# Reordering the first transfers and the early slots of an attention and mixture-of-experts kernel

### What is the reference?

```python
# x: (16, 512, 128), 16 heads of 8 channels, 8 experts of 256 hidden units
q, k, v = (x @ W.T + b for each of Wq, Wk, Wv), split into heads
scores = where(mask, -inf, q @ k.T * attn_scale)
x = layernorm(x + softmax(scores) @ v @ Wo.T + bo)
probs = softmax(x @ Wg); the two best experts of a token, shares normalised to 1
y = sum over those experts of share * (relu(x @ W1[e] + b1[e]) @ W2[e] + b2[e])
x = layernorm(x + y)
```

### Which lines change?

Six things change. The ones in the key rows of groups 2 and 3 (four transfers on SyncE's queue, behind zeros written by GpSimd and ScalarE) now come with the zeros, as ScalarE's bias, for all eight heads. The bias of the own projection came in eight transfers of one column each on SyncE's queue; it comes in four on ScalarE's, and VectorE picks and sums it. The xT of batch 1 is loaded at the start. `write_stack` writes the two high parts first and the low part last. Batch 1 is projected, split and written in slots 1 and 4 (before: 13 and 16), and its reads lose their floor of slot 18. The loads of w2, x and w1 stand in slot 6 (before: -9 and 2), the splits of the weights from slot 24 (before: 8) at every fifth slot (before: sixth), the token sums in slots 30 and 45 (before: 9 and 35).

```diff
-ZERO_STEPS = (2, 1, 1, GH)
+ZERO_STEPS = (2, 1, GH, GH)
-            put(max(first - UNITS * HEADS + UNITS * GH + 1, 18), "read_stack", gg)
+            put(first - UNITS * HEADS + UNITS * GH + 1, "read_stack", gg)
-    for w, slot in ((1, 13), (0, 16)):
+    for w, slot in ((1, 1), (0, 4)):
         for half in range(2):
             put(slot, "project_own", 1, w, half)
         put(slot, "split_own", 1, w)
         put(slot + 1, "write_stack", 1, w)
-    put(-9, "load_w2")
-    put(2, "load_w1")
+    put(6, "load_w2")
+    put(6, "load_w1")
     for i in range(W_PIECES):
-        put(8 + 6 * i, "split_high", i)
-        put(10 + 6 * i, "split_low", i)
-    put(9, "residual_in", 0)
-    put(35, "residual_in", 1)
+        put(24 + 5 * i, "split_high", i)
+        put(26 + 5 * i, "split_low", i)
+    put(30, "residual_in", 0)
+    put(45, "residual_in", 1)
...
@@ SyncE @@
-            for g in range(NG):
-                for w, column in ((0, BQ), (1, BK)):
-                    sp.dma_start(own_bias[GH * D * g:GH * D * (g + 1), w:w + 1],
-                                 rows[:, :, column + g:column + g + 1], ...)
+            sp.dma_start(xT[:, 1, :], xT_in[1]).then_inc(xT_loaded[1], 16)
             def load_w1():
                 sp.dma_start(x_tok[:, 0], x_in[0]).then_inc(x_loaded[0], 16)
-                sp.dma_start(xT[:, 1, :], xT_in[1]).then_inc(xT_loaded[1], 16)
                 sp.dma_start(w1, w1_in).then_inc(w1_loaded, 16)
                 sp.dma_start(x_tok[:, 1], x_in[1]).then_inc(x_loaded[1], 16)
-            def place_ones():
-                ...
-                for j in range(GH):
-                    at = ROWS * j + SPLIT * D
-                    heads = k_head.rearrange("p (g h) t -> p g h t", h=GH)[at:at + 2, STACKED_GROUPS:NG, j, :]
-                    sp.dma_start(heads.bitcast(F32), high[at:at + 2, KEYS[0], :]...)
             def write_stack(b, w):
-                for s in range(SPLIT):
+                for s in sorted(range(SPLIT), key=lambda s: s == 2 - w):
             def read_stack(n):
-                if n == STACKED_GROUPS:
-                    sp.wait_ge(ones_in, 16 * GH)
-                if b:
+                if not b:
+                    sp.wait_ge(keys_zeroed[g], ZERO_STEPS[g])
+                else:
...
@@ GpSimd @@
-            G.memset(k_head[:, 2 * GH:3 * GH, :].bitcast(F32), 0.0).then_inc(keys_zeroed[2], 1)
-            pool.wait_ge(own_bias_loaded, 16 * 2 * NG)
-            G.tensor_tensor(own_bias[:, 0:1], own_bias[:, 0:1], packed[:, SCALE:SCALE + 1], ALU.mult).then_inc(own_bias_set, 1)
...
@@ ScalarE @@
-            for j in range(GH):
-                A(tiles(k_head[:, 3 * GH + j, :]), ident[...], ACT.Identity, scale=0.0).then_inc(keys_zeroed[3], 1)
+            for g in range(NG):
+                act.dma_start(bias_in[GH * D * g:GH * D * (g + 1), :],
+                              packed_in.rearrange("(j r) c -> j r c", r=ROWS)[:, 0:D, BQ:BQ + 2 * NG])...
+            act.wait_ge(one_rows_set, 1)
+            for h in range(STACKED_GROUPS * GH, HEADS):
+                A(tiles(k_head[:, h, :]), ident[...], ACT.Identity,
+                  bias=one_rows[:, h % GH:h % GH + 1], scale=0.0).then_inc(keys_zeroed[h // GH], 1)
...
@@ VectorE @@
+            V.tensor_reduce(one_rows[:, :], ident...[:, :, SPLIT * D:SPLIT * D + 2], AX.X, ALU.add)
+            V.tensor_reduce(group_of[:, :], ident.rearrange("p (g r) -> p g r", r=ROWS), AX.X, ALU.add)
...
+            dve.wait_ge(own_bias_loaded, 16 * NG)
+            link(V.tensor_tensor(own_in, own_in, group_of..., ALU.mult))
+            link(V.tensor_reduce(own_bias[:, :], own_in, AX.X, ALU.add))
+            V.tensor_scalar(own_bias[:, 0:1], own_bias[:, 0:1], packed[:, SCALE:SCALE + 1], None, ALU.mult)
```

More of the change, by code:

```diff
@@ L214, in moe_attention_kernel @@
         own_bias = sb("own_bias", [P, 2])
+        bias_in = sb("bias_in", [P, 2 * NG])
+        group_of = sb("group_of", [P, NG])
+        one_rows = sb("one_rows", [P, GH])
         wvo = sb("wvo", [P, 2, P])
@@ L294, in moe_attention_kernel @@
         queries_in = [sem(f"queries_in{g}") for g in range(NG)]
-        ones_in = sem("ones_in")
+        one_rows_set = sem("one_rows_set")
         own_bias_loaded = sem("own_bias_loaded")
@@ L468, in _ @@
             sp.dma_start(wvo[:, :, :], wvo_in).then_inc(wvo_loaded, 16)
-            rows = packed_in.rearrange("(j r) c -> j r c", r=ROWS)[:, 0:D, :]
-            for g in range(NG):
-                for w, column in ((0, BQ), (1, BK)):
-                    sp.dma_start(own_bias[GH * D * g:GH * D * (g + 1), w:w + 1],
-                                 rows[:, :, column + g:column + g + 1],
-                                 allow_slow_non_contiguous=True).then_inc(own_bias_loaded, 16)
+            sp.dma_start(xT[:, 1, :], xT_in[1]).then_inc(xT_loaded[1], 16)
             def load_w2():
@@ L494, in place_keys @@
                                      high[r, KEYS[n % len(KEYS)], :].bitcast(F32)).then_inc(keys_in[h], 16)
-            def place_ones():
-                for g in range(STACKED_GROUPS, NG):
-                    sp.wait_ge(keys_zeroed[g], ZERO_STEPS[g])
-                for j in range(GH):
-                    at = ROWS * j + SPLIT * D
-                    heads = k_head.rearrange("p (g h) t -> p g h t", h=GH)[at:at + 2, STACKED_GROUPS:NG, j, :]
-                    sp.dma_start(heads.bitcast(F32), high[at:at + 2, KEYS[0], :].bitcast(F32).unsqueeze(1).broadcast_to(
-                        [2, NG - STACKED_GROUPS, T])).then_inc(ones_in, 16)
             def write_stack(b, w):
-                for s in range(SPLIT):
+                for s in sorted(range(SPLIT), key=lambda s: s == 2 - w):
                     part, ready = ((own_high, own_high_done), (own_low, own_low_done))[int(s == 2 - w)]
@@ L557, in _ @@
                 place_keys(g)
-            place_ones()
             for w in (1, 0):
@@ L604, in _ @@
                               wqk.rearrange("p g w (j r) -> p g w j r", r=ROWS)[:, :, w, :, 0:D]).then_inc(own_copied, 1)
-            pool.wait_ge(packed_loaded, 16)
-            pool.wait_ge(own_bias_loaded, 16 * 2 * NG)
-            G.tensor_tensor(own_bias[:, 0:1], own_bias[:, 0:1], packed[:, SCALE:SCALE + 1], ALU.mult).then_inc(own_bias_set, 1)
             G.memset(q_base[:, 2, :].bitcast(F32), 0.0).then_inc(stack_zeroed, 1)
@@ L949, in _ @@
             A = nc.scalar.activation
-            act.wait_ge(ident_set, 1)
-            for j in range(GH):
-                A(tiles(k_head[:, 3 * GH + j, :]), ident[:, :].unsqueeze(1).broadcast_to([P, NT, P]),
-                  ACT.Identity, scale=0.0).then_inc(keys_zeroed[3], 1)
+            for g in range(NG):
+                act.dma_start(bias_in[GH * D * g:GH * D * (g + 1), :],
+                              packed_in.rearrange("(j r) c -> j r c", r=ROWS)[:, 0:D, BQ:BQ + 2 * NG]).then_inc(own_bias_loaded, 16)
+            act.wait_ge(one_rows_set, 1)
+            for h in range(STACKED_GROUPS * GH, HEADS):
+                A(tiles(k_head[:, h, :]), ident[:, :].unsqueeze(1).broadcast_to([P, NT, P]),
+                  ACT.Identity, bias=one_rows[:, h % GH:h % GH + 1], scale=0.0).then_inc(keys_zeroed[h // GH], 1)
             act.wait_ge(packed_loaded, 16)
@@ L1116, in link @@
                 dve.wait_ge(dve_link, links[0])
-            for heads in (slice(0, 1), slice(1, GH)):
-                V.memset(k_head[:, heads, :].bitcast(F32), 0.0).then_inc(keys_zeroed[0], 1)
+            V.memset(k_head[:, 0, :].bitcast(F32), 0.0).then_inc(keys_zeroed[0], 1)
+            dve.wait_ge(ident_set, 1)
+            V.tensor_reduce(one_rows[:, :], ident.rearrange("p (j r) -> p j r", r=ROWS)[:, :, SPLIT * D:SPLIT * D + 2],
+                            AX.X, ALU.add).then_inc(one_rows_set, 1)
+            V.tensor_reduce(group_of[:, :], ident.rearrange("p (g r) -> p g r", r=ROWS), AX.X, ALU.add)
+            V.memset(k_head[:, 1:GH, :].bitcast(F32), 0.0).then_inc(keys_zeroed[0], 1)
             for e in range(E):
@@ L1127, in _ @@
             ins.then_inc(bias_set, 1)
+            dve.wait_ge(own_bias_loaded, 16 * NG)
+            own_in = bias_in.rearrange("p (w g) -> p w g", w=2)
+            link(V.tensor_tensor(own_in, own_in, group_of[:, :].unsqueeze(1).broadcast_to([P, 2, NG]), ALU.mult))
+            link(V.tensor_reduce(own_bias[:, :], own_in, AX.X, ALU.add))
+            V.tensor_scalar(own_bias[:, 0:1], own_bias[:, 0:1], packed[:, SCALE:SCALE + 1], None, ALU.mult).then_inc(own_bias_set, 1)
             wg = packed[:, WG:WG + E]
@@ L1130, in _ @@
             V.tensor_tensor(wg_r[:, 1, :], wg, wg_r[:, 0, :].bitcast(F32), ALU.subtract).then_inc(wg_set, 1)
-            dve.wait_ge(ident_set, 1)
             V.tensor_copy(ident_r[:, :], ident[:, :]).then_inc(ident_r_set, 1)
```

### What did one profiled run look like?

How to read it: one execution, slowest core, us unless ns; L and a number is a source line. 1 busy time by engine, 2 the same in 40 slices (tenths; PEclk the granted TensorE clock), 3 DMA queues, 4 the chain that set the end, 5 groups by cost and what they waited for, 6 DMA issues and landing times.

```text
span 206.5 us, 3294 instructions; the slowest of 8 cores (198.0 to 206.5 us)
## 1 busy us (share of the span) xinstructions
PE 168.5 (82%) x1019; PEld 113.6 (55%) x1019; DVE 136.1 (66%) x443; ACT 117.8 (57%) x227; POOL 87.7 (42%) x125
## 2 busy tenths in 40 slices
PE   6869846089999998989979799897959994999860
PEld 4558625065555555575764546554836672588530
DVE  3589874034777868678597423199885807989952
ACT  6394730246875858484554677583745536579611
POOL 8757120053772836322214422172742243554421
PEclk9999995558999999999979999999987998599998
DMA  5312754954641201000000000560000049001001
GB/s 100 107 25 56 226 152 130 342 172 123 187 116 39 67 14 52 27 0 0 0 3 0 2 3 3 178 230 0 3 0 0 2 52 351 10 0 51 0 2 51
DMA packets 8713, 14.84 MB, mean 72 GB/s; under 512 B 1688, under 2 KB 2968, under 8 KB 8440
## 3 DMA queue, kind: packets, MB, share of 16 engines
q1 hardware_dynamic: 8696, 14.64, 24.2%
HBM read 10.51 MB, written 3.70 MB: 69 GB/s over the span
## 4 chain that ended last, share of the span: by engine, by line
PE 39%; DVE 13%; issue 12%; DMA 11%; ACT 8%; SPq 7%; POOL 3%; POOLq 1%; ACTq 0%; DVEq 0%
PE ps L781 10%; PE ps L796 9%; PE ps L751 6%; DVE hs L1265 5%; DMA sbc<-shares 5%; PE ps L880 3%; DMA sbc<-w_in 3%; PE ps L898 2%; DVE k_head L1258 2%; SPq L533 2%; ACT q_full L1006 2%; DMA stacks<-y1l 2%; POOL k_head L679 2%; DVE ps L1150 1%; DMA shares<-scT 1%
## 5 line engine op out<-in xcount | busy, mean ns | idle before, releaser
L1150 DVE CUSTOM_DVE_ANT_0 ps<-ps,neg 128x512 f32<-128x512 f32 (+3 forms) x128 | 60.4, 514 | 32.5 <-PE ps L751 32.0
L1016 ACT ACTIVATE probs<-ps 128x512 f32<-128x512 f32 (+1 forms) x96 | 48.2, 526 | 23.3 <-PE ps L781 23.0
L781 PE MATMUL ps<-q_full,k_head 128*128 128x512 f32 (+3 forms) x128 | 41.3, 373 | 9.6 <-ACT q_full L1006 9.6
L618 POOL TENSOR_SCALAR_AFFINE_SELECT probs<-probs 128x128 f32<-128x128 f32 x64 | 24.6, 407 | 51.7 <-ACT probs L1016 51.7
L751 PE MATMUL ps<-k_head,q_base 128*128 128x512 f32 (+3 forms) x128 | 39.2, 350 | 5.7 <-DMA q_base<-stacks 3.7
L679 POOL TENSOR_TENSOR k_head<-hs,k_head 128x512 fp32r<-128x512 f32 x19 | 27.8, 1472 | 30.8 <-ACT k_head L1067 29.5
L781 PEld LDWEIGHTS ps<-q_full,k_head 128*128 128x128 f32 x128 | 24.3, 200 | 25.6 <-ACT q_full L1006 10.1
L1265 DVE TENSOR_TENSOR hs<-hs,sbc 128x512 f32<-128x512 f32 x32 | 28.6, 926 | 14.4 <-DMA sbc<-shares 14.2
L898 PE MATMUL ps<-k_head,w2h 128*128 128x512 f32 x64 | 26.6, 421 | 2.3 <-DVE k_head L1258 1.0
L751 PEld LDWEIGHTS ps<-k_head,q_base 128*128 128x128 f32 x128 | 23.5, 202 | 8.7 <-DMA q_base<-stacks 4.0
L796 PE MATMUL ps<-probs,v_aug 128*32 128x256 f32 (+2 forms) x384 | 27.3, 365 | 0.7 <-POOL probs L618 0.7
(11 more groups left out here) (124 smaller groups left out, 211.3 us busy)
## 6 DMA issues: line engine op xcount, KB each, us to landing
sbc<-shares SPq DMA_DIRECT2D x16, 256.0 KB, 5.7
stacks<-y1h SPq DMA_DIRECT2D x8, 256.0 KB, 3.2
sbc<-w_in SPq DMA_DIRECT2D x2, 1024.0 KB, 7.8
k_head<-stacks SPq DMA_DIRECT2D x24, 48.0 KB
q_base<-stacks SPq DMA_DIRECT2D x24, 48.0 KB
stacks<-y1l SPq DMA_DIRECT2D x4, 256.0 KB, 3.1
wqk<-wqk_in SPq DMA_DIRECT2D x4, 128.0 KB, 4.3
xT<-xT_in SPq DMA_DIRECT2D x2, 256.0 KB, 4.7
```

What stands on the lines that cost most here:

```text
L618: G.affine_select(out=v, in_=v, compare_op=ALU.is_ge, fill=0.0, base=0, pattern=pattern, channel_multiplier=-1).then_inc(causal, 1)
L781: mm = nc.tensor.matmul(score_bank(n)[:, at:at + T - P * i], k_head[:, GH * g + j, P * i:P * i + P], q_full[:, (NG * b + g) % 2, P * i:T], ...
L1016: A(probs[:, gg % 2, j, at:at + width], score_bank(n)[:, 0:width], ACT.Exp).then_inc(exp_done, 1)
L1150: ins = V.tensor_tensor_reduce(scores, scores, neg[:, T - P * (i + 1):T], 1.0, MASKED, ALU.add, ALU.max, smax[:, GH * g + j, i:i + 1])
```

### How long did it take before?

| what | value |
|---|---|
| time, median of 3 runs | 206.25 us (205.83 to 209.26) |
| profiled execution, own time | 208.21 us |
| its span, slowest core (7) | 206.5 us |
| spans of the eight cores | 198.0 to 206.5 us |
| busy: PE, DVE, ACT, POOL | 168.5, 136.1, 117.8, 87.7 us |
| chain that ended last: PE, DVE, issue, DMA, ACT, SPq | 39%, 13%, 12%, 11%, 8%, 7% |
| x_tok load, ScalarE's first split of w2 | 34.58 us issued, 40.14 us begun |

### What was expected?

The prediction took ScalarE's 11.8 us wait for w2 at the start of attention as the largest hole; 8 us there, 1.8 and about 1 us of projection and about 1 us of clock, about 11 us total, gave 195.0 us, range 191 to 200.

### Faster or slower?

New time over old: 0.956, so faster.

The changed kernel took 197.38 us (median of 4 runs, 196.26 to 205.42) against 207.75 us of the kernel before (205.83 to 210.13): ratio 0.956, 95% interval 0.947 to 0.965. It is faster by over 2%; 195.0 us was forecast, with 191 to 200 us as the range. Some executions of any of these kernels run some per cent longer, with a lower granted clock on one die (205.42 us is one); the ratios and their intervals leave these out and the medians do not, so a ratio is not the quotient of two medians.

What follows compares the result with a forecast made beforehand.

Steps and rivals of the forecast that it cites:

- what then can stop the engines is the 3.7 us wait for queries: Start of attention, once the w2 wait has left the path: only TensorE's 3.7 us wait for group 2's queries remains, nearly hidden.
- the sum: Whole kernel: gains from the shorter hole, the projection off TensorE's path and the clock total about 11 us.
- the hole (8 us): ScalarE's 11.8 us wait for w2: some 2.8 us filled by batch 1 work, 1 us left as wait, 8 us gained.
- the projection (1.8 and 1 us): Batch 1 projection off TensorE's path later: 1.8 us gained in the first half, about 1 us in the second.
- the clock (1 us): TensorE's granted clock, 0.54 in 30 to 40 us, should fall less after a shorter hole, worth about 1 us.
- The stacks near 25 us: SyncE's queue: dropping four transfers of ones takes 2.8 us off, so the last stack lands near 25 instead of 27.83 us.
- The start changes little: Start of the kernel, ahead of attention: little change in time expected; no size given.
- Queries: 1 us of wait forecast: Group 2's queries: nearly hidden by some 2.8 us of batch 1 work on ScalarE in slots 1 and 4; 1 us wait left.
- w2 at 41 to 43 us: w2 load, issued behind reads and extra writes at about 35 us, lands at 41 to 43 us, about when slot 24 comes.
- The rival: Slots 1 and 4 wait for stacks, w2 lands after slot 24: time stays at 204 us; chance 0.10 within 2%.

### Why the prediction came out, and which of its steps did not

**The main cause was found, but not whole.** The prediction said that the 11.8 us for which ScalarE waited for w2 at slot 8 would go when the split moved to slot 24, and that only the 3.7 us wait for the queries would then be left. The main cause of the gain is that early stages no longer stand in the engines' orders ahead of attention work while their own loads are in flight: the split (w2) and the token sum (x_tok) moved behind the landing of their loads, and the load of batch 1's xT moved ahead of its use. It takes both. With only the splits and sums moved, the kernel took 207.15 us, ratio 0.997: TensorE stood 5.0 us at the projection of batch 1 for an xT that landed at 42.47 us. With that xT loaded at the start as well, 201.96 us, ratio 0.970 (0.963 to 0.978). With all of the change but the later slots of splits, sums and loads, 210.53 us. No run moved the split without the sum, or loaded xT early and changed nothing else.

The step that failed is "what then can stop the engines is the 3.7 us wait for queries": behind the first wait stood two more, for xT and x_tok, issued at 35.05 and 34.58 us. The one for x_tok could be read in the trace of the kernel before (waits of 25 to 60 us: total us, times, longest us), and was as long as that for w2:

```profile
POOL x_tok L643 <- DMA x_tok<-x_tok_in: 11.8, 1, 11.8
```

That the sum held all the same is in part luck: the change happened to remove them too, and the prediction did not use the line that moves xT. What makes up the rest, from 0.970 to 0.956, no run isolates. The wait for the queries is the likely part: it was 1.4 to 4.0 us on all cores where both the start (the first transfers and the zeros and ones ahead of slot 0) and batch 1's slots were the old ones, and at most 1.7 us, on some cores only, where either was new.

**The sum: near, by terms that missed both ways.** The terms for the hole (8 us), the projection (1.8 and 1 us) and the clock (1 us) add up to 11.8 us and were given as about 11. Measured by ScalarE's row maxima, in means of the cores: the first came 1.7 us later, the stretch from the first to those of group 1 fell from 18.8 to 10.2 us, and the stretch from there to the last group from 74.8 to 70.3 us.

**The stacks near 25 us: missed.** The prediction expected the last stacked queries and keys of batch 0 to land near 25 us, with four transfers fewer ahead of them. They landed at 27.28 us, hardly sooner than the 27.83 us before. Of the 2.8 us taken off SyncE's queue the later start ate 1.6 us: the first key placement came at 13.01 us instead of 11.39 us. With the four transfers of the bias issued by SyncE instead of ScalarE, it came at 10.04 us, and the stacks had landed by 23.8 to 24.3 us.

**"The start changes little": missed, by 1.7 us.** The first row maxima came at 24.4 us in the mean of the cores, before at 22.7 us. ScalarE issued four transfers of the bias first, 0.81 to 4.04 us, and only then loaded its table and wrote the zeros. With these issues on SyncE's queue, and VectorE's sum of the bias behind its first two stackings, the first row maxima came at 20.9 us; the two moves were not tried apart. The Trainium skill ("DMA: Bandwidth & Descriptors", Issuing engines are not separate DMA queues) says that starting transfers from several engines saves only the sequencer's time of starting them. Here that time, 3.23 us, was moved from an engine that had it to spare to one that had not.

**Queries: 1 us of wait forecast, none measured for group 2.** In the changed kernel no core's TensorE waited for the queries of group 2; one core waited 0.7 us, at 54.96 us, for those of a later group. The stacks were only 0.8 us sooner in the mean of the cores; the late start and the projection of batch 1 in slots 1 and 4 moved TensorE's need for them. With the old start and the old batch 1 slots, but late splits and early xT, 1.4 to 4.0 us of that wait were there on every core; with the old start alone put back, 0.3 to 1.1 us on three cores; with the old batch 1 slots alone put back, 1.7 us on two.

**The projection of batch 1: over-estimated.** It was priced at 2.8 us off TensorE's path. Put back to slots 13 and 16 in the changed kernel, it made the stretch from the row maxima of group 1 to the last 2.0 us longer (72.3 against 70.3 us), and the last row maxima 1.2 us later (106.1 against 104.9 us); the time did not show it (198.66 us, ratio 0.951).

**The clock: rose as forecast, its price is open.** In 30 to 60 us TensorE was granted 1.00 on every core, where it was granted 0.54 to 0.94 in 30 to 40 us before. The 1 us priced cannot be measured alone. Two kernels had the batch 1 projection in slots 13 and 16: the kernel before with late splits and early xT, at a clock of 0.55 to 0.83 after a wait for queries on most cores, and the changed kernel with these slots put back, at 1.00. In them the stretch from the row maxima of group 1 to the last took 73.9 and 72.3 us; the slots of the loads, the order of the stack writes and the start differ too.

**w2 at 41 to 43 us: missed.** The prediction had w2 issued at about 35 us and landed at 41 to 43 us. It was issued at 37.56 us, behind the six writes of batch 1's stacks, and took 9.4 us, so it landed at 47.0 us; slot 24's split came at 47.74 us, 0.8 us later, and on one core waited 0.2 us for it. With the batch 1 projection back in slots 13 and 16, and so its writes behind the load, w2 was issued at 33.2 to 34.1 us and took 5.0 to 6.7 us. The rival, a hole that only moves to slot 24, was nearer than the prediction thought.

**Not all of the lead reached the end.** 11.4 us at the last row maxima (116.3 to 104.9 us) became 9.6 us of mean span (201.9 to 192.3 us). A late wait and lower clocks behind it on five of the cores, shown below, may take part in this; no run isolated it.

### What carries over to other kernels?

A long wait shows only its first holder: before pricing its removal, list for every engine the next stage in its order that needs a load issued late, and when that load lands, for the hole passes on to the next of them. Move the stage behind the landing, or the load ahead; here only both together paid. And a transfer issued by a compute engine takes its issue time from the work behind it: look for a queue that is idle at that moment.

### What did the runs show of the hardware?

Which core is the slowest was decided late, by a transfer that landed later on some cores and by a wait and a lower clock of TensorE that came with it. In the changed kernel two cores put in their last row maxima at 105.3 (core 2) and 104.7 us (core 3), 0.6 us apart, and ended at 195.3 and 188.5 us. The rows of the two, the piece of their chains of 145 to 166 us that brings the experts' shares of batch 1 (core 2, then core 3), and the windows of 140 to 180 us of core 2 and then of core 3 (length; busy us of PE, PEld, DVE, ACT, POOL; clock, DMA share, GB/s):

```profile
core 2: 195.3 us, clock 0.970
core 3: 188.5 us, clock 0.993
```

```profile
154.21 6.09 DMA sbc<-shares
...
151.41 3.20 DMA sbc<-shares
```

```profile
140.00:160.00 20.00, 17.16 (x72) 12.56 (x72) 10.19 (x35) 8.89 (x16) 5.87 (x5) 0.91 0.18 21
160.00:180.00 20.00, 17.62 (x61) 12.64 (x62) 18.64 (x30) 14.76 (x28) 10.11 (x7) 0.83 0.27 99
```

```profile
140.00:160.00 20.00, 18.66 (x81) 13.24 (x80) 13.54 (x38) 13.49 (x26) 8.41 (x6) 1.00 0.33 105
160.00:180.00 20.00, 17.39 (x72) 12.32 (x71) 19.43 (x31) 13.58 (x24) 10.53 (x8) 1.00 0.05 15
```

The same program ran at 0.91 and 0.83 of the clock on one core and at 1.00 on the other. All eight cores fall into two sets here. On three the shares took 3.2 to 3.3 us to land, TensorE then waited 0.5 us for ScalarE, its clock in 160 to 170 us was 1.00, and the spans were 188.5 to 190.5 us. On five they took 4.3 to 6.1 us, TensorE waited 1.6 to 3.3 us, its clock in 160 to 170 us was 0.66, and the spans were 192.5 to 195.3 us. The lower clock thus came with the longer wait. Between cores 2 and 3 the gap was 2.8 us when this transfer was issued and 5.7 us when it had landed; why it was slower on some cores is not shown.

Earlier, in 10 to 20 us, four cores of the kernel before were granted 0.66 to 0.83 and put in their first row maxima at 23.3 to 24.7 us, where the four at 1.00 did so at 21.7 us; a core's time is thus no finer a measure than that, and means over cores were needed to see the steps of 1 us above.
